# Expert stage of a fused attention and mixture-of-experts layer: units of 256 rows with stationary weights, no transposes of the gated product, and a stored transposed x for the shared expert

## The chip, the cores and the metric

The kernel runs on one core of one Trainium2 chip. The metric is the device time of one execution in microseconds, taken as the median of several runs. Engines are named as in the profile: PE is TensorE's matmul part and PEld its weight load, DVE is VectorE, ACT is ScalarE, POOL is GpSimd and SP is SyncE. A queue name with a q behind it (SPq, ACTq, POOLq) is the engine's sequencer when it issues a transfer or sets a register.

## The reference

The input x has 2 x 2048 rows of 256 numbers in float32. What is computed, with layer normalisations without gain:

```python
x = x + ln(attn(ln(x)))       # gated linear attention, 16 heads of 16
x = x + ln(ffn(ln(x)))        # 8 experts, the two best of each row, and one shared expert

def swiglu(x, w1, w2, w3):
    h = x @ w1                                   # 256 -> 512
    return h * sigmoid(h) * (x @ w2) @ w3        # 512 -> 256
# ffn: for each row the swiglu of its two best experts, weighted by the softmax
# of their two gate values, plus swiglu(x, sw1, sw2, sw3) for every row
```

The attention is a recurrence over time in which each head's 16 x 16 state is multiplied by a gate and then takes up k v^T.

## The kernel before

The program has two phases, written out without loops on all five engines. Their order is fixed by the code, and they meet only in semaphores; `need(eng, sem, n)` and `due(...)` are waits.

**Phase A** does the attention, the second normalisation and the routing in 16 steps of 2 x 128 rows. Every engine runs a loop over i (0, 1, 2, ...) and in each turn handles several steps that are some turns apart (`on(op, i - 3)` is op for step i - 3). The parts that matter here: DVE makes the gate table `gz` of step i - 1 (`gates`, lines 932 to 937); SP stores it to DRAM and reads it back spread over partitions (lines 334 and 346); DVE runs two scans over it (`scan`, line 868), which count up `decay_ready`. At the end of turn i of SP it waits for both scans of this turn, then stores the residual rows x1 of step i - 3 (line 352) and the normalised rows xn2 of step i - 4 (line 356), the latter for the shared expert's use in phase B. PE turns the normalised rows of step i - 3 over (line 757) and ACT copies them out of the PSUM bank into the tile `xn2T` (`turn_xn2`, line 477). There is one such tile. PE multiplies it with the gate weights (`route`, line 767) and PE's next operations, down to the gates of the next step (`project_g`, line 626), stand behind that in its queue. On ACT the masks of q (line 448) and the copy `xnT` (line 404), from which the next step's projections are made, stand behind the copy of `xn2T`. POOL scatters each row of xn2 to the lists of its two experts in DRAM (`xs_scratch`, line 574).

**Phase B** is the expert stage. It works on tiles of 128 rows: 12 tiles of the shared expert, 72 routed tiles (each belongs to one expert, which is read from a table by `value_load`; the table and the number of tiles have room for any routing), then 20 tiles of the shared expert. Products are made in float16 with a high and a low part (three matmuls for one). For a tile PE does 12 matmuls of 512 columns for the two first layers (line 1243, the rows of x stationary, the weights moving), four float32 transposes of the gated product `gg` (line 1234), two transposes of the next tile's x (line 1228), and 12 matmuls of 256 columns for the third weight (line 1253). ACT splits off the high parts `xh` and `gh`, applies Silu (`sl`) and writes the result `ysh`; DVE makes the gated product `gg` and the low parts `xl` and `gl`. In the first tiles DVE also finds the largest weight of each expert (line 1388), and POOL splits the weights into high and low parts. POOL then scatters the routed results to `yt_scratch`. In the last tiles a mixing step for each of the 16 row groups stands between the tile's work on DVE (`mix`, lines 1403 to 1423, and `shift`): the two routed results are added to the shared one, normalised by ACT (`lnc`) and added to the output in DRAM. Up to one mixing step goes with one tile.

## Time and profile before

| | |
|---|---|
| median of 3 runs | 843.62 us (839.34 to 850.48) |
| profiled execution, its span | 864.2 us |
| PE busy in it | 778.7 us (90%) |
| DVE busy | 549.9 us (64%) |
| ACT busy | 442.3 us (51%) |
| mean granted TensorE clock | 0.960 |

The profile is of one execution, whose span is 20.6 us above the median of the runs. Busy times of PE are modelled at their ends, so the spacing of the starts of its matmuls tells more than their duration. Phase A takes the span up to about 355 us and phase B the rest.

### The profile page before, as it was taken

Reading aid. Unit: us, or ns where it says so; the run is one execution under the profiler, and the core shown is the slowest. Engines: PE = TensorE matmul, PEld = TensorE weight load, DVE = VectorE, ACT = ScalarE, POOL = GpSimd, SP = SyncE. Lnnn points to the kernel's source line nnn. Section 1 sums busy time; section 2 is a strip of 40 time slices with the busy share of each in tenths; the row PEclk is TensorE's granted clock in tenths of the full one; section 3 lists DMA queues with packets and bytes.
Section 4 is the critical chain, followed back from the end, with each engine's and each line's share of the span. In section 5 each row is a group of like instructions: output and inputs, shape, how many; then the busy total and the mean of one; then the engine's idle time right before and its main releaser. Section 6 shows DMA issues by size and latency. Waiting matters only on the chain.

```text
span 864.2 us, 25172 instructions
## 1 busy us (share of the span) xinstructions
PE 778.7 (90%) x8205; PEld 553.5 (64%) x8205; DVE 549.9 (64%) x1180; ACT 442.3 (51%) x955; POOL 487.3 (56%) x625
## 2 busy tenths in 40 slices
PE   5689888898999994669999999999999999999991
PEld 5467767777877773346666666666666666666661
DVE  5888987997998994469643334343434343349893
ACT  3545555665666652224455555555555555445552
POOL 4133334876687776675399997666664333303342
PEclk9989989999999997699999999999999999999997
DMA  7423332443335346774111112222222221227984
GB/s 244 117 64 79 103 83 79 137 148 113 113 114 159 104 141 231 229 249 153 47 32 31 28 33 63 76 86 81 82 75 62 63 63 57 57 85 183 186 172 69
DMA packets 61404, 92.70 MB, mean 107 GB/s; under 512 B 7776, under 2 KB 43744, under 8 KB 61280
## 3 DMA queue, kind: packets, MB, share of 16 engines
q1 hardware_dynamic: 43840, 59.48, 24.3%
q0 software_dynamic: 11264, 23.23, 10.1%
q10 hardware_dynamic: 6176, 8.40, 3.2%
q8 instruction: 71, 1.16, 0.6%
q14 instruction: 53, 0.43, 0.2%
HBM read 59.20 MB, written 31.87 MB: 105 GB/s over the span
## 4 chain that ended last, share of the span: by engine, by line
PE 50%; DVE 3%; issue 3%; DMA 3%; POOL 1%; DVEq 1%; ACT 0%; POOLq 0%; SPq 0%; ACTq 0%
PE bank L1243 29%; PE bank L1253 14%; PE bank L1234 5%; PE bank L1228 3%; DMA xt<-xs_scratch 3%; DVEq L48 1%; DVE cmb L1403 1%; DVE cmb L1409 1%; DVE gg L1455 0%; DVE xl L1444 0%; POOL rsc L1507 0%; DVE state L914 0%; DVE stc L1414 0%; POOL x L593 0%; POOLq L1527 0%
## 5 line engine op out<-in xcount | busy, mean ns | idle before, releaser
L1243 PE MATMUL bank<-W,xh 128*128 (+1 forms) x832 | 250.9, 384 | 4.8 <-DVE xl L1444 3.4
L1437 DVE TENSOR_TENSOR gl<-bank,gh 128x512 f16<-128x512 f32 x104 | 71.8, 690 | 157.4 <-ACT gh L1293 154.1
L1243 PE MATMUL bank<-W,xl 128*128 (+1 forms) x416 | 159.2, 383 | 0.0
L1253 PE MATMUL bank<-W,gh 128*128 (+1 forms) x832 | 141.9, 273 | 1.1 <-DVE gl L1437 1.1
L1501 POOL DMA_INDIRECT yt_scratch<-ysh,dest x72 | 77.3, 1073 | 103.4 <-ACT ysh L1326 67.6
L1326 ACT ACTIVATE ysh<-bank,w_scale 128x256 f32<-128x256 f32 x104 | 49.2, 474 | 155.1 <-PE bank L1253 133.8
L1455 DVE SCALAR_TENSOR_TENSOR gg<-sl,w_scale,bank 128x512 f32<-128x512 f32 x104 | 77.6, 746 | 78.0 <-ACT sl L1311 60.2
L1243 PEld LDWEIGHTS bank<-W,xh 128*128 128x128 f16 x832 | 81.7, 99 | 60.9 <-issue 4.6
L1253 PE MATMUL bank<-W,gl 128*128 (+1 forms) x416 | 113.4, 273 | 0.0
L574 POOL DMA_INDIRECT xs_scratch<-xn_all,posi x64 | 90.9, 1421 | 27.8 <-issue 15.0
L1253 PEld LDWEIGHTS bank<-W,gh 128*128 128x128 f16 x832 | 81.4, 98 | 32.7 <-ACT ysh L1326 1.3
L626 PE MATMUL bank<-xnT,wT 128*128 128x256 f32 x384 | 91.8, 389 | 1.8 <-ACT xnT L404 1.8
L1293 ACT ACTIVATE gh<-bank 128x512 f16<-128x512 f32 x104 | 61.8, 595 | 53.7 <-PE bank L1234 49.3
L1311 ACT ACTIVATE sl<-bank,w_scale 128x512 f32<-128x512 f32 x104 | 71.4, 687 | 33.9 <-issue 31.8
L626 PEld LDWEIGHTS bank<-xnT,wT 128*128 128x128 f32 x384 | 70.9, 191 | 18.0 <-issue 6.2
L868 DVE TENSOR_TENSOR_SCAN W<-W,diag 128x1024 f32<-128x1024 f32 x32 | 71.9, 2278 | 6.7 <-DMA W<-gate_scratch 6.4
L1243 PEld LDWEIGHTS bank<-W,xl 128*128 128x128 f16 x416 | 41.1, 99 | 50.3 <-issue 2.2
L1234 PEld LDWEIGHTS bank<-ident,gg 128*128 128x128 f32 x416 | 51.8, 142 | 27.8 <-issue 7.1
L1234 PE MATMUL bank<-ident,gg 128*128 128x128 f32 x416 | 63.1, 275 | 6.3 <-DVE gg L1455 6.1
L1469 POOL TENSOR_TENSOR wtmp_p<-W,w_scale 128x3072 f32<-128x3072 f32 x8 | 42.5, 5308 | 24.2 <-DVE w_scale L810 23.7
L730 PE MATMUL bank<-W 64*32 64x64 f32 x2048 | 36.4, 222 | 19.9 <-issue 13.8
L1475 POOL TENSOR_TENSOR W<-wtmp_p,W 128x3072 f16<-128x3072 f32 x8 | 48.2, 6024 | 0.6
(183 smaller groups left out, 1363.7 us busy)
## 6 DMA issues: line engine op xcount, KB each, us to landing
W<-gate_scratch SPq DMA_DIRECT2D x64, 256.0 KB
xt<-xs_scratch SPq DMA_DIRECT2D x72, 130.0 KB
ysh<-yt_scratch SPq DMA_DIRECT2D x16, 512.0 KB, 4.5
W<-in_L_ffn_ew_dram ACTq DMA_DIRECT2D x15, 512.0 KB, 3.9
W<-in_L_ffn_ew_dram SPq DMA_DIRECT2D x9, 512.0 KB, 8.8
x_in<-in_L_attn_x_dram SPq DMA_DIRECT2D x16, 256.0 KB, 4.0
out_dram<-x SPq DMA_DIRECT2D x16, 256.0 KB
xs_scratch<-xn_all SPq DMA_DIRECT2D x16, 256.0 KB, 3.4
```

The lines of the kernel that those rows point to most:

```text
L574: pool.indirect_dma_start(xs_d[:, :], bass.IndirectOffsetOnAxis(ap=posi[:, s, b * TOPK + k:b * TOPK + k + 1], axis=0), xn2[s % XB][:, b, : ...
L626: last = mm(dst[:, g * B * P:(g + 1) * B * P], wT[:, n, k, g * P:(g + 1) * P], xnT[s % 2][:, k, :], start=(k == 0), stop=(k == KC - 1))
L868: V.tensor_tensor_scan(dec[:, w, :], gbc[s % 2][:, w, :], free2(diag[:, :, :]), 0.0, ALU.mult, ALU.add).then_inc(S["decay_ready"], 1)
L1234: last = nc.tensor.transpose(pGT[:, c * P:(c + 1) * P], gg[t.side][:, c * P:(c + 1) * P], ident[:, :])
L1243: last = mm(dst[t.side][:, :], a[t.side][:, k, :], W16[:, e, m, s, k * H:(k + 1) * H], start=(n == 0), stop=(n == 3 * KC - 1))
L1253: last = mm(pYB[t.side][:, 0:D], a[t.side][:, c, :], W16[:, e, 2, s, c * D:(c + 1) * D], start=(n == 0), stop=(n == 3 * HC - 1))
L1293: act.activation(gh[u.side][:, :, :].rearrange("p c t -> p (c t)"), pGT[:, :], ACT.Copy)\
L1311: act.activation(sl[t.side][:, :], pH1[t.side][:, :], ACT.Silu, scale=w_scale[:, 0, e])\
L1326: act.activation(dst, pYB[u.side][:, 0:D], ACT.Copy, scale=w_scale[:, 2, e])\
L1437: V.tensor_tensor(gl[u.side][:, :, :].rearrange("p c t -> p (c t)"), pGT[:, :], gh[u.side][:, :, :].rearrange("p c t -> p (c t)"), ALU.sub ...
L1455: V.scalar_tensor_tensor(gg[t.side][:, :], sl[t.side][:, :], w_scale[:, 1, e], pH2[t.side][:, :], ALU.mult, ALU.mult).then_inc(T["gg_ready ...
L1501: pool.indirect_dma_start(yt_d[:, :], bass.IndirectOffsetOnAxis(ap=dest[:, j:j + 1], axis=0), ysh[:, EARLY + j % RING, :], None).then_inc( ...
```

## The change

Phase B works in units. A unit is 256 rows (a pair of tiles) or, for routed tiles that are left over, 128 rows (a single). There are 16 shared units, 31 pairs and 9 singles: 5 shared units, the 31 pairs, the 9 singles, and 11 shared units, in that order. In the first layers the weights are now stationary and the rows of x move: a matmul has 256 columns (128 in a single) and its result has the hidden dimension on the partitions, so that the gated product needs no transpose. A pair is done in two halves of 2 x 128 hidden numbers. DVE writes the gated product back into the PSUM bank. The shared expert's x is no longer turned over in phase B: phase A stores the tile `xn2T` itself, and the unit loads it. The rows xn2 are no longer stored for it. POOL's first pass over an expert's weights is a multiplication by a per-partition scalar instead of one by a broadcast tensor. The mixing steps go one or two to a unit, over the last units and past the end. The core of the diff:

```diff
-            def store_xn2(s):
-                need(sp, S["xn2_ready"], B * (s + 1))
-                sp.dma_start(xs_by_step[s], xn2[s % XB][:, :, 0:D]).then_inc(xs_stored[s % XB], 16)
+            def store_xT(s):
+                need(sp, S["xn2T_ready"], s + 1)
+                sp.dma_start(xT_d[s], free2(xn2T[:, :, :])).then_inc(xT_stored[s % 2], 16)
...
-                on(store_xn2, i - 4)
+                on(store_xT, i - 4)
...
             def turn_xn2(s):
                 need(act, S["xn2T_done"], s + 1)
                 need(act, S["gate_done"], s)
+                need_dma(act, xT_stored, s - 1)
                 act.activation(free2(xn2T[:, :, :]), X1[:, :], ACT.Copy).then_inc(S["xn2T_ready"], 1)
...
+        shared = [Unit("shared", c, 2) for c in range(C)]
+        routed = [Unit("pair", n, 2, 2 * n) for n in range(PAIRS)]
+        routed += [Unit("single", n, 1, 2 * PAIRS + n) for n in range(SINGLES)]
+        units = shared[:EARLY] + routed + shared[EARLY:]
...
+        MIX0 = T0 + 2
+        MIXING = LATE - 1
+        done = [(n + 1) * C // MIXING for n in range(MIXING)]
+        mixes = {MIX0 + n: list(range(done[n - 1] if n else 0, done[n])) for n in range(MIXING)}
...
+            def hidden(t, e, h):
+                n = t.half0 + h
+                R = t.rows
+                x_h, x_l = (a[t.u % 2][:, 0:KC * R].rearrange("p (k r) -> p k r", k=KC) for a in (xh, xl))
+                pe.wait_ge(T["xl_ready"], t.u + 1)
+                for m, dst, free, done in ((0, pH1, "silu_ready", "h1_done"), (1, pH2, "gl_ready", "h2_done")):
+                    need(pe, T[free], n - 1)
+                    for i in range(t.blocks):
+                        c = h * t.blocks + i
+                        for k in range(KC):
+                            at = k * H + c * P
+                            for s, a in ((0, x_h), (0, x_l), (1, x_h)):
+                                last = mm(dst[n % 2][:, i * R:(i + 1) * R], W16[:, e, m, s, at:at + P], a[:, k, :],
+                                          start=(k == 0 and s == 0 and a is x_h), stop=(k == KC - 1 and s == 1))
+                    last.then_inc(T[done], 1)
...
+            before = None
+            for t in units + [None]:
+                if t is not None:
                     e = expert_of(pe, t)
+                    hidden(t, e, 0)
+                if before is not None:
+                    project(*before)
+                if t is None:
+                    break
+                following = unit_at(t.u + 1)
+                if following is not None and following.routed:
+                    turn_x(following)
+                if t.halves == 2:
+                    hidden(t, e, 1)
+                before = (t, e)
```

ACT's turn for unit u is, in this order: `gh` of the last half before, Silu and `gh` of the first half, the result of unit u - 1, `xh` of unit u + 1 (and the two `tag` copies of a routed one), Silu of the second half, and the normalising of mixing steps. DVE's turn is: `gl` of the last half before, a first mixing step if there are two, the gated product and `gl` of the first half, `xl` of unit u + 1, a mixing step, the gated product of the second half. Of the work that DVE does beside the tiles (the table, the largest weights, the scales), two parts go with a unit where one went with a tile.

Three places show how the order moves. First, ACT in a turn of phase A, from the copy of `xn2T` (L477 before, L443 after) to the gates of the next step (L410, L376); X1 is the bank that the tile is copied from. Before:

```order
L477 ACTIVATE xn2T<-bank 128x512 [waits gate_done,xn2T_done]
L448 ACTIVATE W<-qT,qmask 128x512 [waits A_done,qT_ready]
L448 ACTIVATE W<-qT,qmask 128x512
L404 ACTIVATE xnT<-bank 128x512 [waits v_done,xT_done]
L410 ACTIVATE eg<-bank,hbg 128x2x2x64 [waits gz_ready,g_done]
L410 ACTIVATE eg<-bank,hbg 128x2x2x64
```

After:

```order
L443 ACTIVATE xn2T<-bank 128x512 [waits xT_stored0,gate_done,xn2T_done]
L414 ACTIVATE W<-qT,qmask 128x512 [waits A_done,qT_ready]
L414 ACTIVATE W<-qT,qmask 128x512
L370 ACTIVATE xnT<-bank 128x512 [waits v_done,xT_done]
L376 ACTIVATE eg<-bank,hbg 128x2x2x64 [waits gz_ready,g_done]
L376 ACTIVATE eg<-bank,hbg 128x2x2x64
```

The sequence is the same; the copy of `xn2T` has one more wait, for the store of the tile of the step before, and the masks, `xnT` and the gates stand behind it.

Second, SP in the same turns, from the store of the gate table to the next one. Before:

```order
L339 DMA x_in<-in_L_attn_x_dram 128x2x256 [waits x1_ready,kT_ready]
L352 DMA out_dram<-x_1 128x2x256 [waits x1_ready,decay_ready]
L356 DMA xs_scratch<-xn_all 128x2x256 [waits xn2_ready]
L334 DMA gate_scratch<-gz 8x2x256 [waits g_loaded0_1,g_loaded0_0,gz_ready]
L346 DMA W<-gate_scratch 64x1024 [waits decay_ready,g_stored0]
```

After:

```order
L301 DMA x_in<-in_L_attn_x_dram 128x2x256 [waits x1_ready,kT_ready]
L314 DMA out_dram<-x_1 128x2x256 [waits x1_ready,decay_ready]
L318 DMA xT_scratch<-xn2T 128x512 [waits xn2T_ready]
L296 DMA gate_scratch<-gz 8x2x256 [waits g_loaded0_1,g_loaded0_0,gz_ready]
L308 DMA W<-gate_scratch 64x1024 [waits decay_ready,g_stored0]
```

The store that ACT now waits for is the last of SP's turn, at the place of the store of xn2, behind the store of x1 that waits for DVE's scans (`decay_ready`).

Third, DVE in two of the last units, with the mixing steps (`cmb`, `stc`, `mvc`, `vec`). Before, one tile's turn:

```order
L1437 TENSOR_TENSOR gl<-bank,gh 128x512
L1444 TENSOR_TENSOR xl<-bank,xh 128x256
L1429 SCALAR_TENSOR_TENSOR shiftc<-mvc,rsc 128x2
L1455 SCALAR_TENSOR_TENSOR gg<-sl,w_scale,bank 128x512
L1403 SCALAR_TENSOR_TENSOR cmb<-ysh,wts_all 128x256 x2
L1409 SCALAR_TENSOR_TENSOR cmb<-ysh,wts_all,cmb 128x256 x2
L1414 BN_STATS stc<-cmb 128x6 x2
L1420 BN_AGGR mvc<-stc 128x2 x2
L1423 TENSOR_SCALAR vec<-mvc 128x2
```

After, a unit with two mixing steps, from the end of the first one:

```order
L1469 TENSOR_SCALAR vec<-mvc 128x2
L1490 SCALAR_TENSOR_TENSOR bank<-sl,w_scale,bank 128x512
L1483 TENSOR_TENSOR gl_0<-bank,gh_0 128x512
L1497 TENSOR_TENSOR xl<-xsT,xh 128x512
L1476 SCALAR_TENSOR_TENSOR shiftc<-mvc,rsc 128x2
L1453 SCALAR_TENSOR_TENSOR cmb<-ysh,wts_all 128x256 x2
L1457 SCALAR_TENSOR_TENSOR cmb<-ysh,wts_all,cmb 128x256 x2
L1461 BN_STATS stc<-cmb 128x6 x2
L1466 BN_AGGR mvc<-stc 128x2 x2
L1469 TENSOR_SCALAR vec<-mvc 128x2
L1490 SCALAR_TENSOR_TENSOR bank<-sl,w_scale,bank 128x512
L1483 TENSOR_TENSOR gl_1<-bank,gh_1 128x512
```

A unit has two gated products (written to the bank), two `gl`, one `xl` and up to two mixing steps; each `gl` stands directly behind the gated product from which ACT has yet to make `gh`, but for the last half's, which begins the next unit's turn, with nothing between them either.

## Rows read from the trace of the kernel before

**Rows 1.** Busy time by stretch: us, PE, PEld, DVE, ACT, POOL busy (operations), TensorE clock, DMA

```profile
88.00:320.50 232.50, 214.23 (x3801) 171.89 (x3800) 208.00 (x477) 141.50 (x266) 151.91 (x225) 0.97 0.40 116
...
430.00:772.00 342.00, 342.00 (x2255) 227.79 (x2254) 133.02 (x226) 174.29 (x439) 215.38 (x236) 1.00 0.21 62
```

**Rows 2.** Timeline of PE in phase B: start us, us, operation

```profile
601.93 0.38 PE L1253 MATMUL bank<-W,gh 128*128 x2
...
603.25 0.59 PE L1243 MATMUL bank<-W,xh 128*128 x2
...
603.89 0.60 PE L1234 MATMUL bank<-ident,gg 128*128 128x128 f32 x4
...
606.49 0.38 PE L1253 MATMUL bank<-W,gh 128*128 x2
```

**Rows 3.** Timeline of ACT in phase A, the copies of xn2T of steps 1 and 13

```profile
88.19 0.60 ACT L477 ACTIVATE xn2T<-bank 128x512 f32<-128x512 f32 x1
...
320.55 0.60 ACT L477 ACTIVATE xn2T<-bank 128x512 f32<-128x512 f32 x1
```

**Rows 4.** Timeline of SP's transfers in phase A, in the first and last of 13 turns

```profile
89.67 0.46 SPq L356 DMA_DIRECT2D xs_scratch<-xn_all  x1
95.22 0.63 SPq L334 DMA_DIRECT2D gate_scratch<-gz  x1
...
106.84 0.38 SPq L352 DMA_DIRECT2D out_dram<-x  x1
...
309.30 0.64 SPq L334 DMA_DIRECT2D gate_scratch<-gz  x1
...
321.26 0.37 SPq L352 DMA_DIRECT2D out_dram<-x  x1
321.68 0.47 SPq L356 DMA_DIRECT2D xs_scratch<-xn_all  x1
```

**Rows 5.** Line 356, the store of xn2: its landing after its issue

```profile
DMA to landing us min/median/max: 2.6/3.4/4.5
```

**Rows 6.** Timeline of PE in phase A, behind the copy of xn2T

```profile
265.98 0.96 PE L767 MATMUL bank<-gw,xn2T 128*128 128x8 f32 x8
...
267.89 1.99 PE L626 MATMUL bank<-xnT,wT 128*128 128x256 f32 x8
```

**Rows 7.** Timeline of PE in phase A, around a gap

```profile
206.08 0.63 PE L730 MATMUL bank<-W 64*32 64x64 f32 x27 [2.09 <-issue]
206.64 3.25 PE L648 MATMUL bank<-wT,xnT 128*128 128x256 f32 x8
```

**Rows 8.** Busy time by stretch, as in rows 1, behind that gap

```profile
208.00:210.00 2.00, 2.00 (x7) 1.53 (x6) 0.55 (x1) 0.07 (x1) 1.69 (x2) 0.50 0.28 87
```

**Rows 9.** Timeline of DVE in a tile with a mixing step

```profile
785.06 0.88 DVE L1403 SCALAR_TENSOR_TENSOR cmb<-ysh,wts_all 128x256 f32<-128x256 f32 x2
...
787.79 0.69 DVE L1437 TENSOR_TENSOR gl<-bank,gh 128x512 f16<-128x512 f32 x1
...
789.11 0.75 DVE L1455 SCALAR_TENSOR_TENSOR gg<-sl,w_scale,bank 128x512 f32<-128x512 f32 x1 [0.23 <-issue]
789.77 0.87 DVE L1403 SCALAR_TENSOR_TENSOR cmb<-ysh,wts_all 128x256 f32<-128x256 f32 x2
```

**Rows 10.** Groups by line: busy us, mean ns | idle before, releaser

```profile
L1293 ACT ACTIVATE gh<-bank 128x512 f16<-128x512 f32 x104 | 61.8, 595 | 53.7 <-PE bank L1234 49.3 <-remote 2.4 <-issue 2.1
...
L1326 ACT ACTIVATE ysh<-bank,w_scale 128x256 f32<-128x256 f32 x104 | 49.2, 474 | 155.1 <-PE bank L1253 133.8 <-issue 13.6 <-remote 6.5
...
L1444 DVE TENSOR_TENSOR xl<-bank,xh 128x256 f16<-128x256 f32 x104 | 43.0, 414 | 2.9 <-ACT xh L1299 2.4 <-issue 0.5
...
L1299 ACT ACTIVATE xh<-bank 128x256 f16<-128x256 f32 x104 | 39.3, 378 | 4.3 <-PE bank L1228 3.4 <-remote 0.8
...
L1388 DVE TENSOR_REDUCE wmax<-W 128x1 f32<-128x3072 f32 x7 | 23.4, 3341 | 0.0
```

**Rows 11.** Line 1403, the mixing steps: first and last start

```profile
L1403 DVE SCALAR_TENSOR_TENSOR cmb<-ysh,wts_all x32: 473/477/484, 775.9 to 850.2; 128x256 f32<-128x256 f32 x32
```

More of the change, by code:

```diff
@@ L242, in sandwich_kernel @@
         x1_stored = [sem(f"x1_stored{n}") for n in range(2)]
-        xs_stored = [sem(f"xs_stored{n}") for n in range(XB)]
+        xT_stored = [sem(f"xT_stored{n}") for n in range(2)]
         scattered = [sem(f"scattered{n}") for n in range(XB)]
@@ L247, in sandwich_kernel @@
         s_total = sem("s_total")
+        s_counted = sem("s_counted")
         s_pad = sem("s_pad_rows")
@@ L1463, in pool_b @@
+            shift(C - 1)
+            assert next(beside, None) is None
         def pool_b(pool):
```

649 lines of the change are left out of this document (342 added, 307 removed).

## The prediction

> **What bounds the kernel now.** I read the busy time by stretch first. From 430 to 772 us PE is busy for all of 342 us at full clock, and no other engine passes 215 us [rows 1]. There the expert stage is PE's stream of columns, and its timeline gives the prices by the starts of its matmuls [rows 2]: 12 matmuls of 256 columns from 601.93 to 603.25 us, 0.110 us each; three of 512 from 603.25 to 603.89, 0.213 each; a tile every 4.56 us (601.93 to 606.49). 4.56 - 12 x 0.110 - 12 x 0.213 leaves 0.68 us for the six transposes, 0.113 each. In phase A nothing is alone at its limit: from 88 to 320.5 us PE works 214 of 232.5 us and DVE 208 [rows 1]. There the turn is set by a ring of waits across the engines, which is read from the timelines of ACT and SP: the copy of `xn2T` stands at 88.19 us for step 1 and at 320.55 for step 13 [rows 3], 12 turns of 19.36 us. This ring is where I put my forecast, because the change adds a wait to it.
>
> **The added wait in phase A.** The copy of step s + 1 now waits until the store of step s has landed. SP issues this store where the store of xn2 stands now, behind the store of x1, and that one waits for both scans of DVE in the same turn. Before, the copy of step 1 starts at 88.19 and the store of step 0 is issued at 89.67; the copy of step 13 starts at 320.55 and the store of step 12 is issued at 321.68 [rows 3, 4]. The order of the program says that these are the pairs in question. A store of this size lands 3.4 us after its issue (2.6 to 4.5) [rows 5]. So at step 1 ACT would stand for 89.67 + 3.4 - 88.19 = 4.9 us. Two buffers' worth of semaphores does not help, as there is one tile.
>
> Who waits behind it: on ACT the masks, `xnT` and the gates of the next step; on PE the gate matmuls at 265.98 us and the projection at 267.89 [rows 6], which follow the copy at once and from which `gz` comes. And SP's next store comes from that `gz`. That closes a ring, so the delay is not paid once but in each turn. Its length: from the copy to the store of the gate table 95.22 - 88.19 = 7.0 us [rows 3, 4]; from there to the store of x1, which is the store, spread and scans of the gates, 106.84 - 95.22 = 11.6 us in the first turn and 321.26 - 309.30 = 12.0 in the last [rows 4], of which I take 12.0; to the issue of the next store 321.68 - 321.26 = 0.4 us [rows 4]; its landing 3.4 [rows 5]. The sum is 22.8 us a turn for 19.36.
>
> PE's clock comes on top. PE's work is 214 / 232.5 x 19.36 = 17.8 us a turn [rows 1], so that it would stand for some 5 us in each, most of it in one piece just ahead of the gate matmuls. After a gap of 2.09 us at 206.08 [rows 7] the granted clock is 0.50 from 208 to 210 us, the lower of its two levels, 1.2 GHz [rows 8], and eight matmuls take 3.25 us [rows 7]. A stretch of 3.4 us at half clock costs 1.7 us, and it lies on the ring, since what follows the gap is the way to `gz`. From nothing to 3.4 us is possible; I take 1.7. A turn is then 24.5 us. 12 x (24.5 - 19.36) = 62, and the first stall 5, less some 3 that the last steps, which have no scans ahead, give back: **+64 us**. Bounds: with landings of 2.6 us, gates of 11.6 us and the clock held, a turn is 21.6 us and the term +27; with landings of 4.5 and 3.4 us for the clock it is 27.3 us and +97.
>
> At the end of phase A the first shared unit needs store and load of the last tile one behind the other, as before, but from `xn2T`, which is copied a little later than xn2 is ready: +1 us, nothing to +3.
>
> **Pairs.** A pair has 48 matmuls of 256 columns for the first layers, 24 for the third, and four transposes of x: 72 x 0.110 + 4 x 0.113 = 8.37 us, for 2 x 4.56 = 9.12 [rows 2]. The columns are the same; what goes is the transposes of the gated product, and what is added is shorter matmuls (2 x 0.110 for 0.213). I count 29 pairs in the steady stretch: 29 x 0.75 = **-22 us**. A stream of 256-column matmuls without the long ones between is not in the trace; the 12 in a row keep 0.110 with a weight load each [rows 2]. Buffers cover the rest: `gl` of the last half is needed only 24 + 12 matmuls after its half ends, 3.9 us, for about 2 us of gated product, `gh` and `gl` [rows 9, 10].
>
> **Singles.** Here a matmul of the first layers has 128 columns, and there are 48. Their spacing isn't in the trace. Not under half of 0.110, 0.055; the gate matmuls of eight columns come every 0.96 / 8 = 0.120 us with float32 weights [rows 6], so half of this, 0.060, for the load of float16 weights; at the worst 0.110, as if a load of weights set the pace [rows 2]. I take 0.065, near the second: 3.1 us. Also, a single has no second half behind the transposes of the next x: ACT writes the result (0.47 us) and makes `xh` (0.38), DVE makes `xl` (0.41), and PE stands until then, about 1.3 us behind the end of the third layer [rows 10]. 3.1 + 12 x 0.110 + 1.3 = 5.7 us, for 4.56. Nine singles and the longer third layer of the pair ahead: 9 x 5.75 + 1.3 - 41.0 = **+12 us** (+7 to +31).
>
> The Trainium skill ("TensorE: Matmul & The Clock Gate", section "Back-to-back issue gap") gives about 81 ns as the sustained spacing at 128 columns; with it the singles would cost 7 us more. Its sustained 131 ns at 512 columns disagrees with this trace's 213 ns [rows 2], so I don't build on the first.
>
> **Largest weights.** In seven tiles DVE also reduces 3072 numbers, 3.34 us [rows 10], and is the bound there. A unit's turn has two of them, two gated products, two `gl` and an `xl`, and stands twice for `gh` (0.60 us and the signals) because `gl` directly follows the gated product: about 11.2 us for two tiles of 4.85 (3.3 + 0.6 + 0.3 + 0.65, by the starts in [rows 9]). That costs 5 us over 3.5 units, and the tiles around them win as much. I take 0 (-5 to +6).
>
> **At nothing.** The table of units has some 20 short operations more on DVE, beside PE's first half unit and its slow start; if that cover is gone, 4 us. POOL's other form of the first pass can only shorten the split of the weights, and the pairs find each expert's weights split well ahead, since POOL works 215 of 342 us in the steady stretch [rows 1]. PE's new waits at the start of phase B are for things long done.
>
> **Mixing.** On DVE a mixing step is 787.79 - 785.06 = 2.7 us and its shift 0.2; a gated product 789.77 - 789.11 = 0.66, `gl` as much at 0.6 [rows 9]. A unit with two steps is then 2 x 2.95 + 3.15 + 2 x 0.75 of standing for `gh` = 10.5 us; one with one step 8.3, since `xl` there waits for ACT behind the third layer. DVE sets the pace, for PE needs 72 x 0.110 = 7.9. Five such units and four such: 85.7 us. Before, the first mixing step starts at 775.9 us, its tile at 771.4, and the last one at 849.8, 14.4 us ahead of the end [rows 11]. Before: 8 tiles and 92.8 us, 129 us. After: two plain units 15, to the end of their third layer 5, then 86, and the last step starts 1.5 us later and needs 14.4: 122 us. **-7 us** (-15 to +8).
>
> The sum: 64 + 1 - 22 + 12 + 0 - 7 = +48 us on the profiled execution, 864.2 to 912 us. The profiled execution lies 20.6 us above the median of the runs, 843.6 us; with the same ratio, 912 / 864.2, that median becomes **890 us**.
>
> **Rivals.** *The wait in phase A costs nothing*, because ACT falls so far behind SP that the store has always landed. Then the expert stage alone counts: 1 - 22 + 12 - 7 = -16, 827 us. For it speaks that ACT is busy for only 141 of 232.5 us [rows 1]. It decides at a copy that comes 3.8 us or more later than now against the scans; but a later copy makes later gates and later scans, which is the ring again. *The wait holds but the clock doesn't fall*: 12 x 3.44 + 2 = 43 for 64, 869 us; against it stands the gap of 2.09 us with a clock of 0.50 behind it [rows 7, 8]. *The change wins*, with a price of the other sign: the ring is cut to 19.36 because the scans run ahead of the copy, singles cost 0.055 us a matmul (-4) and mixing goes at PE's pace of 7.9 us a unit (-15): 827 - 19 = 808 us. The point from which it decides is that the store's issue comes 3.4 us or more ahead of the copy. *Worse than forecast*: with landings of 4.5 us and singles at 0.110 us, 843.6 + 48 + 13 + 19 = 924 us.
>
> **How the numbers follow.** Forecast 0.55; clock holds 0.19; wait costs nothing 0.11; the change wins 0.04; worse 0.11. The range of 848 to 920 us reaches over the first two with the bounds of phase A, and leaves 0.15 below (the rivals without a cost) and 0.05 above. Two per cent, about what a measurement of this kernel can tell from no change, are 827 and 860 us. Of the forecast and the rival with the clock some 0.07 lie below 860, and the rival without a cost is split at 827: faster 0.09, same 0.15, slower 0.76.
>
> **What would show it.** In phase A: ACT's copy of `xn2T` idle for 3 us or more with a DMA store of `xT_scratch` as releaser, a turn of 24 to 25 us, phase B beginning some 65 us later, PE busy share there down to 0.73 and a granted clock of about 0.9. In the pairs: PE without a gap and a pair every 8.4 us. In singles: PE waits for `xl` of 1 us or more. In the last units: DVE busy at 0.85 or more and PE waiting for `gl`. I am wrong if the copies come every 19 to 20 us as now. Then the expert stage decides, and a total near 827 us would follow.

## The result, and the profile after

The changed kernel takes 927.96 us (median of 4 runs, 926.51 to 930.04), the kernel before 844.03 (4 runs, 839.34 to 850.48): a ratio of 1.097 with a 95% interval of 1.092 to 1.102. That is slower, as forecast, but 38 us over the forecast of 890 and 8 over the end of its range. The profiled execution took 926.51 us with a span of 924.8. It lies 1.5 us under its median; that of before, 865.9 us, lay 22 above its own, so a second one was taken (below). The medians here are of all executions of a run, while the ratios and their intervals leave out those in the chip's slower state, so that the two can differ by a little over half a per cent. A stand is a time in which an engine is idle ahead of an operation; the number in brackets behind a row is its length, with what ended it.

The page of the changed kernel, its first lines and the clock by slices:

```profile
span 924.8 us, 25806 instructions
...
PE 760.0 (82%) x9151; PEld 635.0 (69%) x9151; DVE 558.1 (60%) x1139; ACT 409.7 (44%) x793; POOL 468.6 (51%) x624
...
PEclk9899998898989897958999999999999999999995
```

**Phase A.** The timeline of ACT, the copy of `xn2T` for step 1, two in the middle and step 13, as in [rows 3], and then SP's DMA issues around the two in the middle:

```profile
88.54 0.60 ACT L443 ACTIVATE xn2T<-bank 128x512 f32<-128x512 f32 x1 [3.38 <-DMA xT_scratch<-xn2T]
...
231.81 0.60 ACT L443 ACTIVATE xn2T<-bank 128x512 f32<-128x512 f32 x1 [2.35 <-DMA xT_scratch<-xn2T]
...
255.08 0.60 ACT L443 ACTIVATE xn2T<-bank 128x512 f32<-128x512 f32 x1 [6.79 <-DMA xT_scratch<-xn2T]
...
378.18 0.60 ACT L443 ACTIVATE xn2T<-bank 128x512 f32<-128x512 f32 x1 [0.93 <-DMA xT_scratch<-xn2T]
```

```profile
228.78 0.46 SPq L318 DMA_DIRECT2D xT_scratch<-xn2T  x1
238.43 0.63 SPq L296 DMA_DIRECT2D gate_scratch<-gz  x1
...
251.65 0.38 SPq L314 DMA_DIRECT2D out_dram<-x  x1
252.09 0.46 SPq L318 DMA_DIRECT2D xT_scratch<-xn2T  x1
```

The ring can be followed row by row: copy at 231.81, gates stored at 238.43, `x1` at 251.65, the tile at 252.09, the next copy, released by that store, at 255.08. Twelve turns from 88.54 to 378.18 are 24.14 us each, for 19.36 [rows 3]. (The number in brackets on a late row, 0.93, is ACT's idle time alone; the releaser is what counts.) Averaged over the twelve, the links are 8.45 (copy to gates), 12.32, 0.43 and 2.93 us, which add up to 24.13.

The clock, from PE's timeline at the copy of 255.08 and from windows: the twelve turns, the stretch behind that copy, and one behind the copy at 109.70 (columns: length; busy time and count of PE, PEld, DVE, ACT, POOL; granted clock, DMA share, GB/s):

```profile
255.82 1.09 PE L627 MATMUL bank<-ident,xn 128*128 128x128 f32 x4 [6.13 <-ACT xn2T L443]
```

```profile
88.50:378.00 289.50, 231.87 (x3796) 183.11 (x3797) 206.41 (x470) 140.25 (x265) 154.95 (x224) 0.89 0.33 94
...
255.50:257.50 2.00, 1.68 (x9) 1.71 (x9) 0.00 (x0) 1.95 (x4) 1.92 (x5) 0.50 0.18 65
...
112.40:115.80 3.40, 3.40 (x18) 2.21 (x11) 1.68 (x7) 0.00 (x0) 0.48 (x1) 0.50 0.03 5
```

The way from the copy to the gates shows the clock. In four of the twelve turns the granted clock is 1.00 on all of it, and it takes 6.62 or 6.63 us. In three turns, such as that of 109.70, the clock is 1.00 for nearly 3 us and 0.50 for the 3.4 us behind them, and the way takes 8.27 us. In five turns it is 0.50 from the copy on, and the way takes 9.5 to 10.4 us. The mean of 8.45 is therefore 6.63 and 1.8 us for the clock.

**The expert stage**, by stretches (first five units; pairs; singles; the rest, with the mixing):

```profile
411.00:469.00 58.00, 44.27 (x340) 35.99 (x340) 46.56 (x61) 17.70 (x31) 35.56 (x29) 0.87 0.65 214
469.00:727.00 258.00, 255.80 (x2340) 230.21 (x2341) 117.07 (x163) 122.39 (x250) 180.47 (x197) 1.00 0.22 64
727.00:795.00 68.00, 56.10 (x584) 43.92 (x582) 17.75 (x29) 21.52 (x56) 18.73 (x33) 1.00 0.14 45
795.00:924.00 129.00, 91.62 (x804) 77.99 (x804) 83.12 (x216) 55.60 (x99) 33.99 (x36) 0.92 0.53 119
```

PE is full in the pairs alone. In the steady part two pairs stand 8.30 us apart (xh at 577.26 and 585.56 us). One single, from its xl to PE's last first-layer matmul and its third layer:

```profile
743.33 0.42 DVE L1497 TENSOR_TENSOR xl<-bank,xh 128x256 f16<-128x256 f32 x1 [1.45 <-ACT xh L1304]
743.89 0.23 PE L1248 MATMUL bank<-xh,W 128*128 128x128 f16 x1 [1.27 <-DVE xl L1497]
...
745.64 0.35 PE L1248 MATMUL bank<-xh,W 128*128 128x128 f16 x2
...
745.89 0.35 PE L1248 MATMUL bank<-xh,W 128*128 128x128 f16 x2
...
747.94 0.23 PE L1248 MATMUL bank<-xh,W 128*128 128x128 f16 x1
748.17 0.41 PE L1261 MATMUL bank<-W,gh 128*128 x2
...
749.52 0.38 PE L1232 MATMUL bank<-ident,xt 128*128 128x128 f32 x2
```

That is 48 matmuls of 128 columns in 4.28 us, 0.089 each on the whole. Within them the spacing isn't even: of three neighbours from 745.64 to 745.89, 0.083 each on average, two follow 0.06 us behind the one before and the third 0.12. The third layer takes 1.35, two transposes 0.22 and the rest, 1.4, is PE standing: 7.3 us a single. A mixing unit, on DVE:

```profile
842.20 0.87 DVE L1453 SCALAR_TENSOR_TENSOR cmb<-ysh,wts_all 128x256 f32<-128x256 f32 x2
...
846.34 0.69 DVE L1483 TENSOR_TENSOR gl<-bank,gh 128x512 f16<-128x512 f32 x1 [0.66 <-ACT gh L1288]
...
847.44 0.69 DVE L1497 TENSOR_TENSOR xl<-xsT,xh 128x512 f16<-128x512 f32 x1 [0.40 <-ACT xh L1304]
...
849.09 0.88 DVE L1453 SCALAR_TENSOR_TENSOR cmb<-ysh,wts_all 128x256 f32<-128x256 f32 x2 [0.89 <-ACT lnc L1329]
```

DVE stands for gh as forecast, and also for xh, which the forecast had counted only in units with one step, and for lnc, which it had not counted. From 827.38 to 888.64 us, six units, DVE is busy for 45.6 of 61.3 us: 0.74, where 0.85 or more was to be seen.

### The profile page after: what moved, and what is told of

Read it like the earlier page. It is cut to its first block, busy times and chain, and to the rows that moved or that the text cites. A ratio compares the mean times of both kernels' runs of the same rounds, so it can differ in the third digit from the quotient of the medians.

```text
span 924.8 us, 25806 instructions
## 1 busy us (share of the span) xinstructions
PE 760.0 (82%) x9151; PEld 635.0 (69%) x9151; DVE 558.1 (60%) x1139; ACT 409.7 (44%) x793; POOL 468.6 (51%) x624
## 4 chain that ended last, share of the span: by engine, by line
PE 37%; DVE 11%; issue 4%; ACT 4%; POOL 1%; ACTq 1%; DVEq 0%; POOLq 0%
PE bank L1248 23%; PE bank L1261 12%; DVE bank L1490 2%; DVE wmax L1437 2%; PE bank L1232 1%; DVE cmb L1453 1%; DVE cmb L1457 1%; ACT xh L1304 1%; ACT gh L1288 1%; DVE stc L1461 1%; DVE xl L1497 1%; DVE gl L1483 1%; ACT ysh L1322 1%; ACT lnc L1329 1%; DVE mvc L1466 0%
## 5 line engine op out<-in xcount | busy, mean ns | idle before, releaser
L1248 PE MATMUL bank<-xh,W 128*128 128x256 f16 (+1 forms) x1792 | 298.0, 268 | 32.9 <-DVE xl L1497 32.7
L1248 PE MATMUL bank<-xl,W 128*128 128x256 f16 (+1 forms) x896 | 238.6, 267 | 0.0
L1248 PEld LDWEIGHTS bank<-xh,W 128*128 (+1 forms) x1792 | 176.1, 98 | 62.6 <-issue 20.0
L1288 ACT ACTIVATE gh<-bank 128x512 f16<-128x512 f32 x103 | 61.3, 596 | 184.8 <-DVE bank L1490 184.8
L1490 DVE SCALAR_TENSOR_TENSOR bank<-sl,w_scale,bank 128x512 f32<-128x512 f32 x103 | 77.7, 754 | 89.5 <-PE bank L1248 88.8
L595 PE MATMUL bank<-xnT,wT 128*128 128x256 f32 x384 | 103.1, 424 | 1.9 <-ACT xnT L370 1.9
L1248 PEld LDWEIGHTS bank<-xl,W 128*128 (+1 forms) x896 | 88.6, 99 | 9.2
L1322 ACT ACTIVATE ysh<-bank,w_scale 128x512 f32<-128x512 f32 (+1 forms) x56 | 36.5, 652 | 68.9 <-PE bank L1261 67.8
L1497 DVE TENSOR_TENSOR xl<-bank,xh 128x512 f16<-128x512 f32 (+1 forms) x40 | 25.3, 632 | 61.8 <-ACT xh L1304 61.8
L562 POOL TENSOR_TENSOR x<-ln_o,x_in 128x512 f32<-128x512 f32 x16 | 20.3, 1267 | 76.7 <-ACT ln_o L364 76.7
L699 PEld LDWEIGHTS bank<-W 64*32 64x32 f32 x2048 | 28.7, 107 | 26.3 <-issue 21.2
```

The costliest lines, as they stand in the source:

```text
L595: last = mm(dst[:, g * B * P:(g + 1) * B * P], wT[:, n, k, g * P:(g + 1) * P], xnT[s % 2][:, k, :], start=(k == 0), stop=(k == KC - 1))
L699: last = mm(pY[u][r * 32:(r + 1) * 32, col:col + TS], vpu[s % 2][own, u, b, g * GH + 2 * r + even, lo:lo + 2 * DH], probs[own, b, w, c, g, ...
L1248: last = mm(dst[n % 2][:, i * R:(i + 1) * R], W16[:, e, m, s, at:at + P], a[:, k, :], start=(k == 0 and s == 0 and a is x_h), stop=(k == K ...
L1288: act.activation(gh[t.u % 2][h][:, :], pH2[n % 2][:, :], ACT.Copy).then_inc(T["gh_ready"], 1)
L1490: V.scalar_tensor_tensor(pH2[n % 2][:, :], sl[n % 2][:, :], w_scale[:, 1, e], pH2[n % 2][:, :], ALU.mult, ALU.mult).then_inc(T["gg_ready"], 1)
```

## The experiments

The kernel before, run beside each of them, had a median of 848.9 to 849.6 us. "With the early store" is the changed kernel with the edit of the fourth experiment; "850 us" is that and the singles ahead. The edits are shown abridged; three points mark what is left out.

**before_again.** The kernel before, unedited.

> The kernel before, unchanged: a second profile. The first profiled execution took 865.9 us with a span of 864.2, some 20 us above the median of the runs (844); that of the changed kernel lies at its own median (926.5 to 928). Theory: the first profile of before was a single late one, and this one comes near 844; then the stage in which it is shorter tells where the 20 us were. If phase A (12 copies of xn2T 19.36 us apart in the first profile) gives them, a turn comes out at 17.7 to 18.5 us. Rival: the 20 us lie behind it, in the first expert tiles (tiles 6 and 7 stood 10.6 us apart) and at the end; then the turn stays at 19.3 to 19.4 and the stages behind are shorter. Second rival: every profiled execution of this kernel is long; then this one takes 862 to 868 us again.

Measured: 846.96 us, span 844.6. The 20 us were that one execution's. The marks of the stages in this profile (copies for steps 1 and 13; xl of tiles 1, 11, 73 and 83):

```profile
80.74 0.60 ACT L477 ACTIVATE xn2T<-bank 128x512 f32<-128x512 f32 x1
...
310.27 0.60 ACT L477 ACTIVATE xn2T<-bank 128x512 f32<-128x512 f32 x1
...
344.35 0.42 DVE L1444 TENSOR_TENSOR xl<-bank,xh 128x256 f16<-128x256 f32 x1
...
390.91 0.40 DVE L1444 TENSOR_TENSOR xl<-bank,xh 128x256 f16<-128x256 f32 x1
...
672.16 0.41 DVE L1444 TENSOR_TENSOR xl<-bank,xh 128x256 f16<-128x256 f32 x1
...
717.71 0.41 DVE L1444 TENSOR_TENSOR xl<-bank,xh 128x256 f16<-128x256 f32 x1
```

The same marks in the three profiles give the stages, in us (xl of the first shared unit, the first pair, the first single and the first late unit in the changed kernel):

| stage | before, first profile | before, second | after | after less second |
|---|---|---|---|---|
| start to first xl | 354.5 | 344.4 | 411.5 | +67.1 |
| first ten tiles | 56.6 | 46.6 | 57.5 | +10.9 |
| next 62 tiles (31 pairs) | 281.3 | 281.3 | 258.0 | -23.2 |
| next ten tiles (nine singles) | 45.6 | 45.6 | 67.9 | +22.3 |
| to the end | 126.3 | 126.9 | 129.9 | +3.0 |

The kernel before has 72 routed tiles and the changed one 71, so that its nine singles stand against ten tiles. Half of the 20 us lay ahead of the first tile (7.5 of them ahead of the first copy shown, 3 in the twelve turns) and half in the first ten tiles, 5.6 us of it in one stand of DVE with no releaser (at 385.86 us). A turn of phase A is 19.13 us here: neither theory had the place quite right. That the first profile is the odd one in the first ten tiles is seen again in the next run, where they take 46.8 us.

**before_ring.** The kernel before with the wait alone.

```
     def turn_xn2(s):
         need(act, S["xn2T_done"], s + 1)
         need(act, S["gate_done"], s)
+        need_dma(act, xs_stored, s - 1)
```

> The kernel before with one wait added and nothing else: the copy of xn2T of a step waits until SP's store of xn2 of the step before has landed, from the same place of SP's program and of the same 256 KB. Theory (the ring): this wait alone makes the turn of phase A 23.5 to 24.5 us for 19.4, and the time 57 to 77 us longer, 900 to 920 us for 844. Rival (something else in the change, as the layout of the store, the order of the loads or the DMA traffic, lengthens phase A): the wait alone costs under 15 us, and the time stays under 860.

Measured: 922.74 us, 1.089 (1.082 to 1.095) of before, and 12 turns of 24.76 us. One link of its ring on ACT:

```profile
311.03 0.60 ACT L478 ACTIVATE xn2T<-bank 128x512 f32<-128x512 f32 x1 [5.77 <-DMA xs_scratch<-xn_all]
```

The stages behind the first xl are those of before_again to within 1.5 us (46.8, 281.3, 45.5 and 125.4). So the wait by itself gives the whole loss in phase A; the layout of the store and the rest of the change add nothing to it. The loss, 73 us between the medians, lies in the 57 to 77 of the theory, while the turn is 0.3 us over its range and the time 3 us over its 920.

**two_copies.** Two tiles in turn, so that the wait goes two steps back.

```
-xn2T = sa("xn2T", ...)
+xn2T = [sa(f"xn2T{n}", ...) for n in range(2)]
...
-        need_dma(act, xT_stored, s - 1)
+        need_dma(act, xT_stored, s - 2)
```

> The changed kernel with two tiles xn2T0 and xn2T1 in turn, so that a copy waits for the store two steps back. Theory (the ring): the store two steps back has long landed, the copies come every 19.3 us again and 57 us go: a profile of 868 us; 848 to 870 in the timed runs, the lower end if the first profile of before was late by 20 us in phase A alone. The expert stage stays as it is in the changed kernel. Rival (the traffic or the order of SP's queue lengthens phase A): the turn stays over 23 us and the time over 915.

Measured: 866.38 us, 1.018 (1.011 to 1.025) of before; turns of 18.94 us. That is 62 us less than the changed kernel, and of its loss of 84 us against before 17 are left.

**store_first.** One tile, an earlier place for the store.

```
     for i in range(FIRST, LAST):
+        on(store_xT, i - 4)
         on(store_gates, i - 1)
 ...
         on(store_x1, i - 3)
-        on(store_xT, i - 4)
```

> The changed kernel, still with one tile xn2T and the wait for its store, but SP issues this store at the head of its turn, ahead of the waits for the gates and the scans. Theory (the ring runs through SP's place behind the scans, not through the landing): the store leaves within 2 us of its copy and has landed some 13 us before the next copy, so that the turn falls to 19.3 us and the time is that of the kernel with two tiles, 848 to 870 us. Rival (the landing of 3 us alone, or the write of 256 KB, costs the turn): 3 us a turn stay, some 40 us, and the time is 890 or more.

Measured: 864.14 us, 1.017 (1.010 to 1.024) of before; turns of 19.30 us. ACT's timeline and then SP's:

```profile
238.26 0.60 ACT L443 ACTIVATE xn2T<-bank 128x512 f32<-128x512 f32 x1
...
255.85 0.60 ACT L443 ACTIVATE xn2T<-bank 128x512 f32<-128x512 f32 x1
```

```profile
242.01 0.47 SPq L318 DMA_DIRECT2D xT_scratch<-xn2T  x1
248.03 0.63 SPq L296 DMA_DIRECT2D gate_scratch<-gz  x1
```

The store leaves at 242.01, some 3.8 us behind its copy (the theory had 2), and the next copy at 255.85 has no stand. The tile, the write and the wait are all still there: what cost 60 us was the place in SP's program behind the scans.

**after_warm.** The clock's share of the ring.

```
+    def keep_warm(s):
+        need(pe, S["v_ready"], NU * min(s + 3, C))
+        for n in range(7):
+            mm(X0[:, 256:512], wT[:, 0, 0, 0:P], wT[:, 1, 0, :], ...)
 ...
+        on(keep_warm, i - 3)
         on(turn_xn, i)
```

> The changed kernel with the wait left in, and seven more matmuls in each turn of phase A (256 columns of float32, about 3.0 us, of two constant tiles into a part of a bank that nothing reads), issued while PE stands for the copy of xn2T. Their result is used nowhere. In the changed kernel this stand is 6.1 us at 249.7 and 4.9 at 154.5, and the granted clock behind it is 0.50 for 6 us; where it is 1.7 to 2.8 us, the clock stays at 1.00. Theory (the clock's fall lengthens the ring by 1.3 to 1.7 us a turn, on average): the stands fall under 3.2 us, the clock holds, and the turn goes from 24.1 to 22.8 us: 910 to 916 us for 928. Rival (the lower clock lies beside the scans and costs nothing): 926 to 932 us.

Measured: 935.03 us, and turns of 24.16. The clock did hold better, as the window over the twelve turns shows:

```profile
88.50:378.00 289.50, 260.95 (x3978) 210.73 (x3976) 208.48 (x477) 140.82 (x268) 152.94 (x224) 0.94 0.32 93
```

but the way from the copy to the gates stayed at 8.31 us on average. In three turns PE reached the extra matmuls only when the copy was already done (10.1 to 10.7 us), and paid there what it won elsewhere. Both theories missed the time, and the run doesn't decide between them; what it is longer than the changed kernel lies outside the twelve turns (4.7 us of it ahead of the first). The turns of the changed kernel itself say more. The expectation read the clock as 1.00 behind the short stands, which holds only just behind them: as shown above, it fell some 3 us later in three of those seven turns. Against the four turns at the full clock the other eight took 1.6 and 2.9 to 3.8 us more for this link, 1.8 us a turn over the twelve. It is a comparison within one trace and not an experiment.

**singles_ahead.** With the early store, and around a single:

```
 # PE
+        if ahead: turn_x(following)
         if before is not None: project(*before)
 ...
 # ACT
+        if ahead: high_x(following)
         if before is not None: rows_out(*before)
```

> The kernel with the early store (864 us), with one more edit: around a single unit PE transposes the next x ahead of the third layer of the unit before, and ACT makes xh ahead of the copy of the result. Theory (a single of 7.35 us is 48 matmuls of 0.083 to 0.089 us, 12 of 0.110, two transposes, and 1.3 us of standing for xl): the stand goes and singles come every 6.1 us; 9 to 12 us less, 853 to 856 us. Rival (DVE's chain of gated product, gh and gl is what the single waits for): the gap only moves to the third layer and the time stays at 862 or more.

Measured: 849.69 us, 1.002 (0.998 to 1.006) of before. The singles come every 6.28 us (xl at 678.30 and 684.58) and PE's stand for xl is gone:

```profile
679.30 0.23 PE L1248 MATMUL bank<-xh,W 128*128 128x128 f16 x1 [0.26 <-issue]
```

The nine singles and what is around them shrank from 68.5 to 56.2 us, as the theory had it. The median fell by 14 us, a little more than its 9 to 12.

**low_g_late.** With the early store, DVE's side work ahead of the first half's gl.

```
     gated(t, 0, e)
+    for c in steps: add_step(c)
+    next(beside, lambda: None)()
     low_g(t, 0)
     low_x(following)
-    for c in steps: add_step(c)
-    next(beside, lambda: None)()
```

> The kernel with the early store (864 us), with one more edit: DVE does its side work (the reduction of the largest weights, a mixing step) between the gated product of the first half and its gl, in place of behind gl and xl. Theory (DVE sets the pace of these units and stands 0.66 us for gh twice and 0.4 to 0.9 for xh and lnc): one stand of 0.66 us and most of the one for xh go in each unit with side work: 3 units with two reductions and 10 mixing units at 1.0 us each, 10 to 13 us less, 851 to 855 us. Rival (PE or the transfers set the pace there, or the stand moves to the next wait, for lnc): under 4 us.

Measured: 875.35 us, 1.034 (1.027 to 1.041) of before: slower than without the edit by some 11 us. In the units with two reductions the stands did go, 10.6 us for 11.6 in two of them; but the first unit took 13.3 us for 8.4, with the table of units now ahead of its gl, and the stage gained nothing (58.2 for 57.3). In the last stage, 142 us for 130, the stand moved to lnc and grew, which the rival had named but not sized:

```profile
799.32 0.88 DVE L1453 SCALAR_TENSOR_TENSOR cmb<-ysh,wts_all 128x256 f32<-128x256 f32 x2 [4.84 <-ACT lnc L1329]
```

**table_split.** With the early store, the table of slots in two pieces.

```
-beside = [units_of_experts, expert_of_slots, rows_of_slots]
+beside = [units_of_experts, expert_of_slots, lambda: (rest_of_slots(), rows_of_slots())]
```

> The kernel with the early store (864 us), with one more edit: of the eight operations on the table of slots (0.71 us each, 5.7 us in one piece ahead of the second gated product of the first unit) the last four are done one slot later. Theory (this piece makes PE stand 3.6 us at 361.6 and drops the clock): the stand falls to about 1 us and the first five units take 3 to 4 us less than 57.3 us; 860 us. Rival (the reductions behind set the end of this stage anyway, so that DVE gets there no sooner): no change, 864 us.

Measured: 866.62 us, 1.019 (1.013 to 1.025): no change. PE's stand of 3.6 us fell to 0.77, and the first five units took 57.9 us for 57.3. The rival is borne out: the table is work on the engine that is the bound, and what one unit won the later ones took. But 1.5 us of what they took is an xl that waited longer for POOL than without the edit (3.64 us for 2.16), so a gain of about 1 us from the edit isn't excluded; the 3 to 4 us of the theory are.

**mix_gap.** On the 850-us kernel: the same order of DVE in the mixing units alone, with ACT's first lnc early.

```
     high_g(t, 0)
+    if len(mixes.get(u, ())) > 1 and finished: normalise_rows(finished.pop(0))
 ...
```

> The kernel with the early store and the singles ahead (850 us), with one more edit, in the mixing units alone: DVE does the second mixing step between the gated product of the first half and its gl, and where a unit has two steps ACT writes the first finished rows (lnc) right behind the first gh, not behind the second silu. Theory (DVE sets the pace in mixing; the late gl alone failed because a second step then waits 3.1 to 4.8 us for lnc, which ACT wrote behind the second silu): with lnc in time the stands of 0.66 for gh, 0.4 to 0.8 for xh and 0.9 for lnc go; a unit with two steps takes 9 to 9.5 us for 10.7, one with one step 8.0 to 8.5 for 9.4; 12 to 16 us less, 834 to 838 us. Rival (ACT, with more ahead of its copy of the result, or the transfers set the pace): under 4 us, 846 or more.

Measured: 850.36 us, 1.003 (0.999 to 1.006): no gain. The stand for lnc is 1.4 us in each unit with two steps. A unit with two steps now takes 11.5 to 11.9 us and one with one step 7.7 to 9.4, and the last stage 128.2 us for 129.8: what one gave the other took.

**early_seven.** On the 850-us kernel; SP's step that shares out the largest weights (`SHARE`) also moves two units on.

```
-RING, LANES = 28, 4
-EARLY = 5
+RING, LANES = 24, 4
+EARLY = 7
...
-beside += [lambda e=e: largest_of(e) for e in range(HEAD, NE)]
+for e in range(HEAD, HEAD + 4): beside += [lambda e=e: largest_of(e), lambda: None]
+...
```

> The same kernel (850 us) with seven shared units ahead of the routed ones for five, and one reduction of the largest weights in a unit for two, but for the last three; nine shared units are left for the end, so that all eight mixing units have two steps; the ring of result tiles is 24 for 28. Theory (a unit of 8.3 us of PE hides one reduction of 3.34 us and not two): the first seven units take some 66 us, for 57.3 and two more of 8.3 = 73.9; the end has two units less, eight at 10.7: 130 becomes about 114 to 116; together 6 to 9 us less, 841 to 844 us. Rival (these stages are set by something else, as POOL's splits or the loads of weights): units of 11 to 12 us stay with one reduction each, and the time is 850 or more.

Measured: 858.11 us, 1.004 (0.999 to 1.008): no gain. The first seven units took 76.6 us where the theory had 66, and the last stage 117.5, with units of 11.7 us for its 10.7. Two units with one reduction took 9.2 and 8.8 us, near the theory's 8.3, but the next took 14.7: its xl of 0.69 us took 5.46, and ended 0.56 us behind an operation of POOL. DVE's timeline, and POOL's:

```profile
388.50 5.46 DVE L1507 TENSOR_TENSOR xl<-xsT,xh 128x512 f16<-128x512 f32 x1 [0.80 <-ACT xh L1307]
```

```profile
387.40 6.00 POOL L1554 TENSOR_TENSOR W<-wtmp_p,W 128x3072 f16<-128x3072 f32 x1
```

**both_edits.**

> Both edits together, with DVE's side work ahead of the late gl from the second unit on. Theory: the first seven units in 62 to 66 us, eight mixing units of 9 to 9.5 us: 826 to 834 us, under the kernel before (849) by 2 per cent. Rival: with two steps in each mixing unit DVE and ACT are full, the edits take each other's gain, and the time is 840 or more.

Measured: 853.64 us, 1.001 (0.998 to 1.005). The first seven units took 70.9 us (the theory had 62 to 66) and the mixing units 10.6 to 12.0 (9 to 9.5). The time is the rival's; that each edit took the other's gain isn't shown, since neither had one alone.

**small_largest.** On the 850-us kernel; the scales of seven experts come from 64 numbers for 3072.

```
-    V.tensor_reduce(..., W[:, e]...(p (m n))..., ALU.max)
+    V.tensor_reduce(..., W[:, e]...(p (m n))[:, 0:64]..., ALU.max)
```

> The kernel with the early store and the singles ahead (850 us); each of the seven reductions of the largest weights takes the largest of 64 numbers in place of 3072, so that the scales of experts 2 to 8 come from fewer numbers. Theory (two reductions of 3.34 us in a unit make DVE the bound of the first units): DVE's 3.34 become some 0.15, the units behind the table take 8.3 us each for 11.6 to 13.1, and the first five units 46 to 49 us for 57.3; 839 to 842 us. Rival (loads of weights or POOL's splits set these units): they stay at 11 us or more and the time at 847 or more.

Measured: 846.92 us (0.999, 0.995 to 1.003). The first five units take 47.7 us for 57.3, with units of 7.7 and 7.9 us, so the theory holds for the stage. The time missed it: the median is 3 us lower than without the edit, for 8 to 11, and that is not clear of the spread of the runs. Of the two profiled executions, this one started the stage 6 us later (350.5 for 344.5), which swallows most of the stage's 9.6, and a new floor shows ahead of the first routed tile:

```profile
398.13 0.69 DVE L1504 TENSOR_TENSOR xl<-bank,xh 128x512 f16<-128x512 f32 x1 [5.10 <-ACT xh L1307]
```

The load of its x waits until POOL has split the first expert's weights, which ends at 393.83 us; SP issues it at 394.07.

**xl_form.** The kernel of early_seven with xl in another form of instruction.

```
-    V.tensor_tensor(xl, x, xh, ALU.subtract)
+    V.scalar_tensor_tensor(xl, x, 1.0, xh, ALU.mult, ALU.subtract)
```

> The kernel with seven early units (858 us), with xl made by DVE's scalar_tensor_tensor (x times 1.0 minus xh) in place of tensor_tensor. In that kernel the xl at 388.5 us took 5.46 us: it ended 0.56 us behind POOL's subtraction, which ran from 387.40 to 393.40. Theory (a DVE operation with both operands in SBUF waits for the end of an operation of POOL that reads SBUF): the other form waits as long where it falls beside one of POOL's operations, some xl of 2 us or more is seen among those that read xsT, and none among those that read a bank. Rival (it is the form tensor_tensor that waits): every xl takes 0.7 to 0.8 us.

Measured: 860.75 us in one run. DVE's row and POOL's:

```profile
392.22 4.55 DVE L1507 SCALAR_TENSOR_TENSOR xl<-xsT,xh 128x512 f16<-128x512 f32 x1 [0.80 <-ACT xh L1307]
```

```profile
390.21 6.00 POOL L1554 TENSOR_TENSOR W<-wtmp_p,W 128x3072 f16<-128x3072 f32 x1
```

The other form waits as long: 392.22 + 4.55 is 0.56 us behind 390.21 + 6.00. None of the 40 that read a bank took over 0.69 us.

## Why the prediction was right, and where it failed

**The ring** was right, place and size. 24.5 us a turn were forecast and 24.14 measured: copy to gates 7.0 and 6.6 (at the full clock), gates to x1 12.0 and 12.3, issue 0.4 and 0.4, landing 3.4 and 2.9, clock 1.7 and 1.8 us. The forecast's clock term came from the gap of [rows 7], behind which the clock of before was 0.50 for 3.4 us (207.2 to 210.6); here it was low for that long in three turns and for about twice as long behind the copy in five, not at all in four. The term is right for the three and as a mean. (The lower bound of +27 left out the first stall, which makes it +28.) before_ring, two_copies and store_first show that it is this wait, from this place of SP's program, and nothing else in the change. The rival "the wait costs nothing" is refuted; "the clock doesn't fall" too, since it fell in eight turns of twelve, though what the fall costs rests on the comparison of turns alone. Growth to the first unit: +57 us against the profile that I used, for +65 forecast, +67 against the undisturbed one. Of the signs that I had named, the releaser and the clock of 0.89 came; PE's busy share there was 0.80 and not 0.73.

**Pairs**: -22 forecast, -23 measured, 8.30 us for 8.37.

**Singles**: the mechanism was right, the term mis-sized. Against nine tiles of before (41.0 us) the singles took 67.9, +27 for the +12 forecast, or 7.3 us each for 5.7. The step that failed is the price of a matmul of 128 columns: on average 0.083 to 0.089 us and not 0.065, which is 10 of these 15 us; the rest is the two transposes of x (0.22), which I left out of the unit, and a stand for xl nearer 1.4 with its signals. I had bounded the price by 0.055 and 0.110 and chosen by the eight-column gate matmuls, halved for float16. Two matmuls of three do come at 0.06 us; the third takes twice that, and the rows that I had didn't show it. The Trainium skill ("TensorE: Matmul & The Clock Gate", "Back-to-back issue gap") gives about 81 ns at 128 columns; the trace's 0.083 agrees within 3%, and I had put it aside because its figure at 512 columns didn't fit.

**Largest weights**: "the tiles around them win as much" is the step that failed. 0 was forecast, +10.9 measured against the undisturbed profile of before. My unit of 11.2 us was near (11.6), but nothing around it won. DVE in a tile of before with a reduction (second profile), and in a unit with two:

```profile
366.08 0.67 DVE L1437 TENSOR_TENSOR gl<-bank,gh 128x512 f16<-128x512 f32 x1
366.68 0.40 DVE L1444 TENSOR_TENSOR xl<-bank,xh 128x256 f16<-128x256 f32 x1
367.01 0.72 DVE L1455 SCALAR_TENSOR_TENSOR gg<-sl,w_scale,bank 128x512 f32<-128x512 f32 x1
367.66 3.33 DVE L1388 TENSOR_REDUCE wmax<-W 128x1 f32<-128x3072 f32 x1
```

```profile
454.84 0.75 DVE L1490 SCALAR_TENSOR_TENSOR bank<-sl,w_scale,bank 128x512 f32<-128x512 f32 x1
456.25 0.69 DVE L1483 TENSOR_TENSOR gl<-bank,gh 128x512 f16<-128x512 f32 x1 [0.66 <-ACT gh L1288]
457.35 0.69 DVE L1497 TENSOR_TENSOR xl<-xsT,xh 128x512 f16<-128x512 f32 x1 [0.40 <-ACT xh L1304]
```

Before, the reduction stands between the gated product and its `gl` and covers ACT's `gh`, so that DVE has no stand and a pair of such tiles takes 9.7 us; in a unit it stands for `gh` twice and for `xh` once, and takes 11.6. Three such units make 5.9 us, the wait of one xl for POOL 2.1 and the unit with the table of slots, 12.5 for 9.3 us, 3.2; less 0.2 for the first unit that is the whole of the 10.9. So the 5 us that I had priced were about right, nothing paid them back, and the table, which I had put at nothing under PE's cover with 4 us if that were gone, was work on the engine that was already the bound. small_largest takes 9.6 us away, but it leaves out the reductions altogether, so it shows that DVE is the bound and not what the stands cost. low_g_late, which puts the reduction back between them, took 1.0 us off each of two such units. In the first profile of before this stage held 10 us that neither the second nor that of before_ring has, so that before seemed to need as much there as the change.

**Mixing**: -7 forecast, +3 measured (+4 against the first profile). The step that failed is the count of DVE's stands: for gh alone, and for xh in units with one step. With 0.4 to 0.8 us for xh everywhere and 0.9 for lnc a unit takes 10.2 us on average (xl at 827.38 and six units later at 888.64) where I had 9.5. Over nine units that is 6 of the 10 us; where the other 4 lie stays open. That DVE sets the pace there fits these rows, in which PE waits for its gl and xl; but low_g_late and mix_gap moved its stands and didn't remove them, so how much lies in them was not shown.

**The sum.** +48 us were forecast on the profiled execution and, by the ratio, +46 on the median; measured were +80 between the undisturbed profiles (the table) and +84 between the medians. So the ratio cost 2 us, and the place of the two profiled executions among their runs 4. The terms cost 32: singles 15, the first units 11, mixing 10, phase A 2, less 1 for the pairs and less 5 for the tile that the change no longer has and that I hadn't booked. All the large ones have one sign. The largest is a price that I took from the wrong neighbour; the others are stands at the borders of units, and work beside them, where I priced what I knew and took the rest for covered. On the first profile of before the change is only 61 us longer, which would have passed for nearly right; it held 20 us that the second profile doesn't have.

**What is left**: with the ring mended the change is still slower by 1.7 to 1.8%; with the singles ahead too it stands level with before (1.002). The 23 us of the pairs are real and go back into singles (+11 even then, against ten tiles), the first units (+11) and the end (+3). No run shows the change with all three mended. No version here beats the kernel before.

## What to carry to other kernels

When a stored tile becomes the source of something later, look at what its store stands behind in the queue that issues it, and whether that work depends on the next copy: one wait of a few microseconds in such a ring cost 60, and moving one line took them back. When work is merged into larger units, look at what used to stand between an operation and the one that waits for another engine's answer: a reduction that hid such a wait of 0.66 us hides nothing once it stands elsewhere. Before a sum is built on one profiled execution that lies off its median, find the stands without a releaser in it and take them out of the stage where they lie; a ratio spreads them over stages that don't have them. Shorter moving streams against more weights are cheap only down to where the spacing stops falling: half the columns (256 to 128) brought 0.110 to only 0.083 on average.

## What the runs showed of the hardware

A subtraction on DVE with both operands in SBUF took 0.69 us alone and 2.77, 5.46 and 4.55 us beside POOL's operations on the weights, and each time ended 0.54 to 0.56 us behind the end of POOL's. In the changed kernel, DVE and POOL:

```profile
443.61 2.77 DVE L1497 TENSOR_TENSOR xl<-xsT,xh 128x512 f16<-128x512 f32 x1 [0.40 <-ACT xh L1304]
```

```profile
443.00 2.84 POOL L1538 TENSOR_SCALAR wtmp_p<-W,w_scale 128x3072 f32<-128x3072 f32 x1
```

The same operation with one operand in a bank never took over 0.69 us, though nine of the changed kernel's forty began while such an operation of POOL ran, so that the stored x brought this wait with it. The Trainium skill ("SBUF — State Buffer", "Who interferes with whom") says that a DVE instruction with two SBUF inputs contends with one of GpSimd that reads SBUF, and that the second to issue blocks until the first is done; the traces agree as to the wait, with these numbers. Which of the two is second can't be read from the starts in the profile: in table_split and mix_gap the subtraction starts 0.27 and 0.52 us ahead of POOL's (388.12 and 388.39, 376.72 and 377.24) and still takes 3.6 and 3.9 us and ends 0.55 behind it.

In the twelve turns of the changed kernel PE's granted clock was 0.50 at once behind its stands of 4.3 to 6.1 us for the copy (five turns). Behind stands of 2.8 us and less it was 1.00 up to the gates in four turns; in three, with stands of 1.7 to 2.0 us, it fell to 0.50 nearly 3 us later. So the length of that stand alone doesn't tell when the clock falls.
